# A four-layer graph kernel: corrections of the adjacency product one place earlier in VectorE's program, the network layers re-spaced, two attention products narrowed

### What is the reference?

```python
def reference(x, adj, ...):
    h = relu(layernorm(x)); x = x + L0(h, h0, a, temp, adj)      # U = softmax over the mask; U @ h, then U @ feat
    h = relu(layernorm(x)); x = x + L1(h, adj, W_proj, W_gcn)    # adj @ (tanh(h W_proj) W_gcn)
    h = relu(layernorm(x)); x = x + L2(h, x2, adj, adj, ...)     # two 3-layer networks on adj @ h and adj @ x2
    h = relu(layernorm(x)); x = x + L3(h, input2, adj, a1, a2)   # softmax over the mask and the row degree; @ input2
    return x

def L0(x, h0, a, temp, adj):
    e = leaky_relu(x @ a[:F] + (x @ a[F:]).T, 0.2)
    U = softmax(where(adj > 0, e, -9e15), axis=1)
    prop_u = U @ x
    rowsum = sum(U * 0.5 * U, axis=1)        # needs the sum of squares as well as the sum
    ...

def L3(input1, input2, adj, a1, a2):
    e = leaky_relu(input1 @ a1 + (input2 @ a2).T, 0.2)
    att = softmax(where(adj > 0, e, -9e15), axis=1) * adj.sum(axis=1)   # sum alone, and the row degree
    return (att * 0.5 + adj * 0.5) @ input2
```

### Which lines change?

`combine_x(0)` is put ahead of the normalisation in VectorE's program, and the following ones move up to match: `combine_x(1)` comes after the first score's sum, `combine_x(2)` ahead of the first `code`, and so on to `combine_x(7)`; the table `COMBINED` starts at strip 8. The transpose of that score (`f1_transposed`) moves from the start of strip 3 to three quarters of strip 2. The right sides keep their stride of 264, but phase "a" multiplies over 262 columns and phase "3" over 260: the last attention drops its second sum, and its ones column moves to place 259. In the third layer, ScalarE makes `hidden(0)` after `nets(1)`, and `hooks_2` has new places for the strips 2 to 5.

```diff
+W_A, W_3 = 262, 260
-COMBINED = {2: (6,), 3: (7,), 4: (8,), 6: (9,), 7: (10,), 8: (11,), 10: (12,), 11: (13,)}
+COMBINED = {3: (8,), 4: (9,), 6: (10,), 7: (11,), 8: (12,), 10: (13,)}
-F1_STRIP = 3
+F1_STRIP = 2
...
             for w in (0, RH):
-                g.did(pool.memset(PA[:, :, w + 262:w + 263], 1.0))
-                g.did(pool.memset(PA[:, :, w + 263:w + 264], 0.0))
+                g.did(pool.memset(PA[:, :, w + W_3:w + RH], 0.0))
...
             ts(VARP, MVP[:, :, 1], EPS, None, ALU.add).then_inc(sm("var_made"), 1)
+            combine_x(0)
...
             red(F1[:], PU, AX.X, ALU.add).then_inc(sm("f1_done"), 1)
             dve.wait_ge(sm("f1_done"), 1)
-            combine_x(0)
+            combine_x(1)
...
             dve.tensor_copy(FT, ps[7][0:T, 0:D]).then_inc(sm("f1t_made"), 1)
-            combine_x(1)
...
+            combine_x(2)
             code(0, range(CH))
...
-                for q in range(4):
+                last = homes is homes_3
+                for q in (0, 2) if last else range(4):
                     c = RH * (q // 2) + 256 + 3 * (q % 2)
                     for h, home in enumerate(homes):
+                        if last:
+                            v.did(dve.memset(home[:, :, c + 3:c + 4], 1.0))
                         v.did(dve.tensor_copy(home[:, :, c:c + 3], E16[...]))
...
-            for w in (0, RH):
-                v.did(dve.memset(RA[1][:, :, w + 262:w + 263], 1.0))
-                v.did(dve.memset(RA[1][:, :, w + 263:w + 264], 0.0))
...
-            combine_x(2)
+            combine_x(3)
             columns(PX, 0, lt(16), homes_a)
+            combine_x(4)
             columns(PX, 1, lt(17), homes_a)
-            combine_x(3)
+            combine_x(5)
...
             code(1, range(CH))
-            combine_x(4)
+            combine_x(6)
...
             columns(PY, 0, lt(18), homes_3)
-            combine_x(5)
+            combine_x(7)
             columns(PY, 1, lt(19), homes_3)
...
-                w3.do(tt(SM[:, 48:50], EVq[:, 0:4:2, 262], EVq[:, 1:4:2, 262], ALU.add))
+                w3.do(tt(SM[:, 48:50], EVq[:, 0:4:2, 259], EVq[:, 1:4:2, 259], ALU.add))
...
-                    ins = A(EVq[:, 2 * it + n, :], ps[b][:, 0:RH], ACT.Copy, scale=MASK_SCALES[n])
+                    ins = A(EVq[:, 2 * it + n, 0:w], ps[b][:, 0:w], ACT.Copy, scale=MASK_SCALES[n])
...
             for s in range(S):
                 sums(s)
-                if s > 0:
+                if s > 1:
                     hidden(s - 1)
                 nets(s)
+                if s == 1:
+                    hidden(0)
...
-                    if done == 0 and s == F1_STRIP:
+                    if done == 96 and s == F1_STRIP:
                         f1_transposed()
...
-            def masked(phase, s, order, banks, right, width, ready, entry, hooks):
+            def masked(phase, s, order, banks, right, stride, width, ready, entry, hooks):
...
-                                            right[jb // 16][:, jb % 16, g * width:(g + 1) * width],
+                                            right[jb // 16][:, jb % 16, g * stride:g * stride + width],
...
                 if s == 2:
-                    return {2: layer(0, 0), 4: layer(0, 1), 6: layer(0, 2), 8: last_out(0),
-                            10: layer(1, 0), 12: layer(1, 1), 14: layer(1, 2)}
+                    return {1: layer(0, 0), 3: layer(0, 1), 5: layer(0, 2), 7: last_out(0),
+                            9: layer(1, 0), 11: layer(1, 1), 13: layer(1, 2)}
                 if s == 3:
-                    return {0: row(0), 2: last_out(1), 4: layer(2, 0), 7: layer(2, 1), 10: layer(2, 2), 11: row(1), 14: last_out(2)}
+                    return {1: row(0), 3: last_out(1), 8: layer(2, 0), 11: layer(2, 1), 13: row(1), 14: layer(2, 2)}
+                if s == 4:
+                    return {0: last_out(2), 6: layer(3, 0), 8: layer(3, 1), 11: row(2), 12: layer(3, 2), 15: last_out(3)}
+                if s == 5:
+                    return {3: layer(4, 0), 6: layer(4, 1), 8: row(3), 9: layer(4, 2), 13: last_out(4)}
```

More of the change, by code:

```diff
@@ L637, in _, with combine_x @@
             ts(VARP, MVP[:, :, 1], EPS, None, ALU.add).then_inc(sm("var_made"), 1)
+            def combine_x(s):
+                dve.wait_ge(sm("ax_high"), 2 * s + 2)
+                hi = EVx[:, s % 2, 0:SW].rearrange("p (i d) -> p i d", d=D)
+                for it in range(2):
+                    stt(hi[:, it, :], ps[2 + 2 * (s % 2) + it][:, D:2 * D], 1.0 / LO, hi[:, it, :], ALU.mult, ALU.add)\
+                        .then_inc(sm("ax_ready"), 1)
+            combine_x(0)
             vec = lambda k: A3[:, k, :].unsqueeze(1).broadcast_to([128, T, D])
@@ L741, in _ @@
                 v.did(ts(TBLt[:, :, k + 1], lt(17), c, None, ALU.mult))
+            homes_a, homes_3 = (PA[:, 0:16, :], RA[1]), (PA[:, 0:16, :], PA[:, 16:32, :])
             def extras(va, vb, homes):
@@ L769, in columns @@
                     v.do(stt(low, hi, -LO, PUH, ALU.mult, ALU.add))
-            homes_a, homes_3 = (PA[:, 0:16, :], RA[1]), (PA[:, 0:16, :], PA[:, 16:32, :])
-            for w in (0, RH):
-                v.did(dve.memset(RA[1][:, :, w + 262:w + 263], 1.0))
-                v.did(dve.memset(RA[1][:, :, w + 263:w + 264], 0.0))
             dve.wait_ge(sm("v_code"), 8)
@@ L1431, in evacuate @@
                             act.wait_ge(sm(f"ax_stored{k}"), 8 * S)
+                w = W_A if phase == "a" else W_3
                 for n, b in enumerate(banks):
-                    ins = A(EVq[:, 2 * it + n, :], ps[b][:, 0:RH], ACT.Copy, scale=MASK_SCALES[n])
+                    ins = A(EVq[:, 2 * it + n, 0:w], ps[b][:, 0:w], ACT.Copy, scale=MASK_SCALES[n])
                 ins.then_inc(sm("ev_" + phase), 1)
@@ L1681, in entry_a @@
                         pe.wait_ge(sm("ax_ready"), 2 * S - 2 + 2 * it)
-                masked("a", s, crossed if s == S - 1 else straight, BANKS_A, RA, RH, ready_a, entry_a, {})
+                masked("a", s, crossed if s == S - 1 else straight, BANKS_A, RA, RH, W_A, ready_a, entry_a, {})
             def norm_transposed(s):
@@ L1719, in entry_b @@
                         pe.wait_ge(sm("ev_free_b"), 2 * s + it - 1)
-                masked("b", s, crossed if s == 0 else straight, BANKS_B, RB, 256, ready_b, entry_b, chain(s - 1) if s > 0 else {})
+                masked("b", s, crossed if s == 0 else straight, BANKS_B, RB, 256, 256, ready_b, entry_b, chain(s - 1) if s > 0 else {})
             def plain(phase, s, it, c8, bank, right):
@@ L1842, in entry_3 @@
                         pe.wait_ge(sm("net_sb0"), S - 1 + it)
-                masked("3", s, crossed if s == S - 1 else straight, BANKS_3, R3, RH, ready_3, entry_3, ending.get(s, {}))
+                masked("3", s, crossed if s == S - 1 else straight, BANKS_3, R3, RH, W_3, ready_3, entry_3, ending.get(s, {}))
             def general():
```

### Where does the old version spend its time?

One profiled execution on the slowest core, in us unless ns is written; L12 is line 12 of the kernel. 1 busy time (PEld: TensorE's weight loads), 2 busy tenths in 40 slices (PEclk: granted clock), 3 DMA queues, 4 the chain that ended last, 5 costly groups with the idle time before them and its releaser, 6 DMA issues. The chain is left out here.

```text
span 1382.7 us, 28702 instructions
## 1 busy us (share of the span) xinstructions
PE 1297.5 (94%) x11759; PEld 1137.2 (82%) x11759; DVE 913.7 (66%) x2929; ACT 495.1 (36%) x845; POOL 79.3 (6%) x107
## 2 busy tenths in 40 slices
PE   4977899999999999999999999999699999899995
PEld 3867789899888888888888888887588888788885
DVE  5959997793666666454445435442878878978784
ACT  3633345443232322266766671112133330000000
POOL 2200000000000000001001101110000000000000
PEclk9989999999999999999999999999899999999998
DMA  9856889885011100211111031113011100211110
GB/s 324 291 177 193 270 304 315 267 259 177 27 43 36 39 17 21 88 35 46 32 31 47 31 106 39 40 35 106 20 38 36 36 16 19 59 33 46 32 43 18
DMA packets 85752, 131.07 MB, mean 95 GB/s; under 512 B 9344, under 2 KB 47392, under 8 KB 84592
## 3 DMA queue, kind: packets, MB, share of 16 engines
q1 hardware_dynamic: 83280, 120.24, 26.9%
q0 software_dynamic: 2336, 8.94, 2.1%
HBM read 105.85 MB, written 23.30 MB: 93 GB/s over the span
## 5 line engine op out<-in xcount | busy, mean ns | idle before, releaser
L1654 PE MATMUL ps<-RR,GH 128*128 128x264 f16 (+1 forms) x3072 | 687.6, 275 | 6.7 <-DVE GH L1046 3.2
L1654 PE MATMUL ps<-RR,AT 128*128 128x264 f16 (+1 forms) x3072 | 687.6, 275 | 0.0
L1654 PEld LDWEIGHTS ps<-RR,GH 128*128 128x128 fp8e4 x3072 | 300.3, 98 | 50.2 <-issue 3.7
L1654 PEld LDWEIGHTS ps<-RR,AT 128*128 128x128 fp8e4 x3072 | 300.6, 98 | 43.8
L1358 ACT ACTIVATE AT<-ps 128x1024 uint8<-128x1024 bf16 x128 | 130.6, 1023 | 172.9 <-PE ps L1578 172.8
L692 DVE TENSOR_SCALAR STG<-F1R,F2N 128x256 uint8<-128x256 f32 x640 | 174.8, 347 | 0.0
L1630 PE MATMUL ps<-RR,AT 128*128 128x256 f16 x1024 | 130.5, 283 | 21.6 <-DVE EV L657 18.8
L1433 ACT ACTIVATE EV<-ps 128x264 f32<-128x264 f32 x128 | 42.6, 384 | 281.5 <-PE ps L1654 249.2
L1468 ACT ACTIVATE AT<-AT,COL 128x2048 fp8e4<-128x2048 uint8 x64 | 126.0, 1993 | 13.4 <-PE ps L1654 13.4
L1630 PEld LDWEIGHTS ps<-RR,AT 128*128 128x128 fp8e4 x1024 | 100.8, 101 | 36.3 <-DVE EV L657 19.6
L1809 PE MATMUL ps<-AT,RR 128*128 128x256 fp8e4 x1024 | 125.7, 275 | 0.1
(11 more groups left out here) (232 smaller groups left out, 1201.5 us busy)
## 6 DMA issues: line engine op xcount, KB each, us to landing
STG<-in_adj_dram SPq DMA_DIRECT2D x128, 256.0 KB, 4.2
BUF<-in_adj_dram SPq DMA_DIRECT2D x128, 256.0 KB, 4.1
r_s<-AT POOLq DMA_DIRECT2D x8, 528.0 KB, 6.3
RR<-r_s SPq DMA_DIRECT2D x2, 2112.0 KB, 8.1
ax_s<-EV SPq DMA_DIRECT2D x16, 256.0 KB, 3.7
BUF<-in_x_dram SPq DMA_DIRECT2D x32, 128.0 KB, 2.2
ra_s<-AT POOLq DMA_DIRECT2D x1, 2112.0 KB, 8.9
RR<-ra_s SPq DMA_DIRECT2D x2, 1056.0 KB, 5.3
```

The costliest lines, as they stand in the source:

```text
L1654: ins = pe.matmul(ps[banks[it][g]][:, 0:width], left(s, jb, it) if g else GHf[:, s % 2, o:o + D], right[jb // 16][:, jb % 16, g * width:(g ...
```

### What were the times without the change?

| | |
|---|---|
| time, median of 3 runs | 1386.1 us (1382.81 to 1387.67) |
| profiled execution: its time | 1386.05 us |
| profiled execution: span, granted clock of TensorE | 1382.7 us, 0.985 |
| TensorE (PE) matmul busy | 1297.5 us, 94% of the span |
| VectorE (DVE) busy | 913.7 us, 66% |
| ScalarE (ACT) busy | 495.1 us, 36% |
| matmuls of `masked` (L1654) | 6144, of which 4096 over 264 columns |
| TensorE waiting for `combine_x` (L657) | 18.8 us in 3 waits |

### What was predicted before the run?

TensorE was taken to set the end almost everywhere (94% of the span is matmul): 1386.1 - 26.5 (opening) + 2 (given back) - 5.4 (columns) - 1.5 (networks) = 1354.7 us, so 1355 us expected, between 1348 and 1366.

### Did it help?

New time over old: 0.985, so faster.

The changed kernel takes 1365.1 us (median of 4 runs, 1360.6 to 1365.4) beside 1384.5 us before (4 runs, 1382.8 to 1387.7): a ratio of 0.985, with a 95% interval of 0.982 to 0.988, so 17 to 25 us faster, or 1.2 to 1.8%. The profiled execution took 1365.4 us, with a span of 1360.4 us and a granted clock of 0.988.

A forecast was written before the change was run, and what follows sets the result against it.

The forecast's parts named there:

- the opening: Opening product, strips 2 to 5: sums moved up remove 26.5 us of a 28.2 us excess, less 2 us given back.
- the third layer: Third layer's networks: re-spacing puts a little more TensorE work ahead of the 11.0 us attention-row waits, saving 1.5 us.
- The forecast's first half: Opening product: each sum stands ready before its strip starts, so strips 2 to 5 lose 26.5 us of their excess.
- what is given back: Opening product: TensorE asks for rows sooner and bunched right-side stores press on the same transfers, costing 2 us.
- would just keep up: Opening stage: VectorE must finish twelve strips of coding sooner; it had idle time and gains some 9 us itself.
- The columns: Both attentions, 2048 matmuls each: 2 and 4 columns fewer at 0.44 ns a column save 1.8 and 3.6 us, 5.4 us.
- The 0.95 put on "faster": Whole kernel: chance 0.95 that the change is faster, with same at 0.03 and slower at 0.02.

### Why was the prediction right in direction and too large?

The forecast was 1355 us, a gain of 31 us; measured were 1365.1 us, a gain of 17 to 25 us by the interval of the ratio. In the two profiled executions the span fell by 22.3 us, 9.1 us less than forecast: 7.5 us are missing in the opening and 2.1 us in the third layer, and 0.5 us came on top elsewhere.

**The main cause of the gain is that VectorE's sums come earlier.** Before, TensorE stood 18.8 us in three waits for them and ran on the slow clock behind each wait. With only their order and the place of the score's transpose changed the kernel took 1367.25 us instead of 1385.05, 17.8 us of the whole. How much of it the order alone gives is not shown: the earlier transpose brings VectorE's coding forward by 10.7 us, and with it the sums behind it, and the two were not measured apart. After the change TensorE's list of waits holds no line for these sums, and the strips 2 to 5 take 70.3 us instead of 98.45. The forecast's first half, that these four strips would run almost at the 17.55 us of a free strip, was right.

**The step that failed is the size of what is given back.** For the opening the forecast took the 28.2 us by which the strips 2 to 5 exceeded free ones, left 1.5 us of them for late loads and gave back 2 us for transfers that press harder: 24.5 us. In the profiled execution strip 6 lost 6.5 us and strip 8 8.6 us over a free strip, where the kernel before had lost 0.9 us in the same two and 2.4 in strip 7. So the strips 6 to 8 lost 15.1 us instead of 3.3, 11.8 us more where 2 had been given back, and the opening came out 17.0 us shorter. Each loss has its own reason:

- In strip 6, the store of the first attention's right side (2112 KB) goes out at 135.6 us. Before, it went out at 146.1 us, just as TensorE came out of 4.1 us of waiting for a sum; now TensorE runs on at full speed, the rows take 6.2 to 8.5 us to land (medians), and it waits 3.5 us for them. With that store cut to a sixteenth (on a kernel that also had two sums later) the rows took 3.6 to 3.8 us, strip 6 took 17.55 us instead of 21.8, and the time fell by 4.1 us. The Trainium skill, page "DMA: Bandwidth & Descriptors", section "Queues, rings and completion order", says that each DMA engine takes turns packet by packet between the queues that have work for it. The trace agrees as far as it goes: it shows no turns of single packets, but SyncE's rows landed late while GpSimd's store was under way.
- In strip 8, TensorE waited 4.5 us for ScalarE, ScalarE, which overwrites what the last attention's right side is made of, 8.5 us for that right side, and VectorE, which makes it, had stood 10.1 and 2.2 us at the sums of strips 6 and 7, whose products did not exist yet. The forecast said that VectorE gains some 9 us by the earlier score transpose and would just keep up. It did gain them, its first coding starting at 94.9 us instead of 105.6, and lost them at these two sums: the right side was finished at 188.9 us instead of 187.4, while TensorE began strip 8 at 181.0 us instead of 204.2. The forecast looked at the end of VectorE's coding and not at the point inside the stage at which ScalarE needs VectorE.

**Taking that second wait away gives back little of it.** With the two sums one place later the right side was ready at about 175 us and the waits for it were gone, but strip 8 took 24.7 us instead of 26.1, because its waiting for rows grew from 1.8 to 5.0 us. (The whole kernel took 1359.6 us, 5.5 us less, but the intervals overlap and 2.3 us of that lie in strip 6.) Cutting the stores of that right side to a quarter, with the first store already cut, did not remove the waiting (strip 8 took 22.5 us against 22.4). The DMA engines were full when those rows came late, at about 400 GB/s; which transfer has to go is open, and a 1024 KB broadcast load that lands at the same time is a candidate that was not tried.

**The columns came out as forecast.** 5.4 us were forecast at 0.44 ns a column. The distance from one matmul to the next fell from 112.64 to 110.98 ns for four columns, 0.42 ns each, and the narrower products alone gave 5.3 us (3.9 to 6.5). The Trainium skill, page "TensorE: Matmul & The Clock Gate", section "Back-to-back issue gap", gives columns/2.4 + 2.5 ns for a single matmul's gap, and says that a stream with weight loads follows another course. Here, with a weight load for each matmul, the trace agrees with the formula: 110.8 and 112.5 ns by it, 110.98 and 112.64 measured.

**The third layer gave nothing, where 1.5 us were forecast.** VectorE's four-chunk coding sets the pace there, as the forecast said itself: from the third network's output to the fourth's, both of which wait for VectorE, it took 17.74 us before and after the change. The step that failed is the 1.5 us for TensorE's work ahead of these waits, a figure without a row behind it. The kernel before with the new places alone gave a ratio of 1.0006 (0.9993 to 1.0019), and the stretch from the layer's first product to the last attention took 196.3 us against 196.2. Work of TensorE that is moved ahead of such a wait only makes the wait longer or shorter. What is more, TensorE's first row of scores now waits 1.4 us for VectorE, and VectorE 5.2 us instead of 0.9 for ScalarE, which makes its input after the second network.

**The range held** (1348 to 1366), but by 0.9 us, less than the executions differ by, so that was luck in part. The 0.95 put on "faster" was too sure: a gain of 1.2 to 1.8% is clear of noise, but stays under the 2% from which a kernel is called faster here; the 2.2% that were forecast lay just above. By the three parts measured alone, 17.8 and 5.3 us and nothing, the whole should have gained about 23 us, inside the interval of 17 to 25.

### What carries over to other kernels?

When a wait of the limiting engine goes, follow the engines that it had kept in step: ask at each point where another engine needs a result whether that engine now arrives before it, and which transfers now go out while it runs. An early call in an in-order program is a wait if its input comes late; put each as early as its reader needs it, not as early as it can go (here putting two such calls back shortened the strip that they held up by 1.4 us, since its rows were late as well). Moving work across a pace set by another engine gained nothing here, while the columns left out of stages in which TensorE runs without a gap were gained in full.

### What did the runs show of the hardware?

The long waits of TensorE in the opening cost more than their length. The windows of the opening after the change (stretch, its length, then busy time of the engines, the granted clock, DMA share and GB/s):

```profile
69.00:139.00 70.00, 70.00 (x768) 64.59 (x767) 62.62 (x131) 35.64 (x47) 3.30 (x6) 1.00 0.83 264
139.00:164.00 25.00, 21.46 (x207) 18.58 (x205) 14.35 (x54) 8.91 (x11) 0.54 (x1) 0.86 0.82 275
164.00:181.00 17.00, 17.00 (x186) 15.66 (x184) 14.56 (x11) 8.80 (x11) 0.00 (x0) 1.00 0.82 253
181.00:207.00 26.00, 19.67 (x194) 16.99 (x192) 25.55 (x63) 8.59 (x11) 3.84 (x7) 0.93 0.86 293
```

The granted clock is full, 2.4 GHz, in the stretches without a wait, and the mean falls to 0.86 and 0.93 where 3.5 and 6.3 us of waits lie: behind these waits TensorE ran at 1.2 GHz for a while (sixteen matmuls in 3.62 us instead of 1.91). Strip 6 lost 6.5 us to 3.5 us of waits, so 3.0 us went with the slow clock. But not every wait did this: in the kernel with only the sums' order changed, strip 6 had a single wait of 2.93 us, the granted clock stayed at 1.00 behind it, and the strip lost 3.1 us. The wait, and the window behind it:

```profile
148.33 0.41 PE L1584 MATMUL ps<-IDB,BUF 128*128 128x128 bf16 x4 [2.93 <-DMA BUF<-in_adj_dram]
...
150.00:152.00 2.00, 2.00 (x25) 1.85 (x23) 0.00 (x0) 1.91 (x2) 0.48 (x1) 1.00 1.06 396
```

The means over a strip also hide when the DMA engines were full. Over the window of strip 6 after the change their busy share is 0.82, at 275 GB/s; just behind the issue of the 2112 KB store, and ahead of the late rows, it was 1.04 to 1.05, that is, they were full:

```profile
138.00:140.00 2.00, 2.00 (x24) 1.84 (x23) 1.97 (x7) 0.81 (x1) 0.00 (x0) 1.00 1.04 430
140.00:142.00 2.00, 2.00 (x25) 1.85 (x23) 2.00 (x9) 1.02 (x1) 0.00 (x0) 1.00 1.05 435
```

So a mean of 275 GB/s did not show that single loads would come late: for some microseconds the engines moved 435 and had no room.
